# Cross attention in a perceiver block: the 257th key moved from the values product into the output product

## The chip, the cores and the metric

The kernel runs on one core of a Trainium2 chip. Its time is the device time of one execution in microseconds (us); the kernel before took 1149.24 us in the median of three timed runs (1147.43 to 1149.33). The core has a matrix engine (TensorE, "PE" in the profile, with its weight loads as "PEld"), VectorE (DVE), ScalarE (ACT), GpSimd (POOL), and SyncE (SP), which here only issues transfers. Each engine runs its own instructions in order and waits on semaphores that others raise.

## The reference

64 sequences of 32 tokens (width 256) pass through a cross attention on 257 keys each, then a self attention of 32 heads, then a gated feed-forward, each with a layer norm before and a residual after. Only the cross attention is touched:

```python
q_big = apply_rope(einsum(q_hk, w_kc_q));  kv_r = apply_rope(kv_c)      # kv_c: 257 keys of 64
scores = einsum(q_big @ W_qr, kv_r @ W_kr);  attn = softmax(scores)     # 16 heads, 257 keys
ctx_c  = einsum('bhsl,bld->bhsd', attn, kv_r)                           # values: the roped keys
ctx_lat = einsum('bhsd,hkd->bhsk', ctx_c, w_kc_kv)
return ctx_lat @ Wo.T                                                   # 16 heads summed
```

257 is two chunks of 128 keys and one more.

## The kernel before

First the weights are folded: per pair of heads a matrix for the queries, one for the scores (`SM`), and `W2`, the product of the value weights with the output weights, [2 x 64 of a head pair, 256]. TensorE makes them, ScalarE copies them to SBUF, VectorE makes the low parts of those kept in two rounded halves.

The cross attention then goes through 16 tiles of 128 tokens (4 sequences). A tile has 8 steps `p`, numbered `n = 8t + p` through all tiles. Step n works on four things at once:

- TensorE: the scores of item n (`L908`; an item is one sequence and half of the heads), the query product of step n (`L876` to `L878`, three f32r matmuls of 256 columns for each product, 6 of them in an even step and 12 in an odd one), in step 2 the output product of the tile before (`L935`, eight matmuls, the sum over 8 head pairs), the transposes of item n-1's weights (`L943`, and `L944` for the 257th key), a transpose of the reciprocals (`L952`, into `RB`), the values product of item n-2 (`L958` for the 257th key, `L962` for the two chunks), and in even steps the product `L979` that ends the queries (`QT`).
- ScalarE: the copy of `QT`, the exponentials of item n with their sums (`L718`), the copy of the transposed weights (`L724`, `L725` for the 257th key), the copy of `RB` (`L730`).
- VectorE: the context of item n-3 times the reciprocals into `ctxT` (`L1277`, which releases the output product), the maximum over the scores of item n (`L1282`), the rope of the queries (`L1296`, `L1297`, `L1301`), the reciprocals (`L1259`), in step 2 the residual (`L1314`), and in steps 3 to 6 a piece of the layer norm of the tile before.
- GpSimd: the sum that ends the query's rope (`L564`), the reciprocals spread over 64 columns (`L572`), the rope of the keys as columns (`L526`, `L531`) and as rows (`L537`, `L539`). The rows `kvn` carry four blocks a sequence: two chunks and two with the 257th key, in row 0 or row 1, zeros elsewhere.
- SP: the keys and rows of each sequence, `load_keys(m)` when GpSimd has used the buffer two before (`kz_roped`), `load_rows(m)` likewise (`kv_roped`).

The order is written out by hand; nothing is scheduled. Tiles 0 to 3 and 12 to 15 are straight code. Tiles 4 to 11 are a loop (`Fori`) of two rounds of four tiles. The last two tiles make no queries. The self attention that follows is a straight round, a loop of three rounds and a straight round; the feed-forward has a loop of its own.

## Time and profile before

| what | value |
|---|---|
| timed runs, median (range) | 1149.24 us (1147.43 to 1149.33) |
| the profiled execution | 1150.66 us, span 1148.7 us |
| granted TensorE clock, mean | 0.993 |
| TensorE busy | 1106.4 us, 96% |
| VectorE, GpSimd, ScalarE busy | 72%, 58%, 51% |
| DMA | 57.68 MB, 50 GB/s in the mean |

The span is what the profiler sees between the first and the last instruction; the execution's own time lies 2 us above it. The cross attention's tiles begin at about 82 us and end near 622, the self attention ends near 1004. In forty equal slices of 28.7 us:

```profile
PE   6989999999999999999988899999999999999998
DVE  5757767787765777666765888777877879676774
ACT  3425454555454554545554576666666767622221
PEclk8999999999999999999999999999999999999999
```

Each digit is the busy share of a slice in tenths, that of PEclk the granted clock. TensorE is at nine tenths or more in all but the first slices and the end of the cross attention.

### The profile page before, as it was taken

The numbers are of one execution on the slowest core, as the hardware profiler recorded it, in microseconds if no ns is written. First come the engines' busy times: TensorE is split into PE (matmuls) and PEld (weight loads), VectorE is DVE, ScalarE is ACT, GpSimd is POOL, SyncE is SP. The second block draws the span as 40 slices with busy tenths as digits, with TensorE's granted clock in tenths as the row PEclk, the third lists the DMA queues.
The fourth block names the chain that finished last, engine by engine and source line by source line (L and its number), as shares of the span: only waits on it lengthen the run. The fifth ranks groups of instructions, "written<-read, shape, count | busy, mean of one in ns | idle before, by whom it ended". The sixth has DMA issues, their size and how long they took to land. (4 is left out here: it accounts for less than half of the span.)

```text
span 1148.7 us, 28781 instructions
## 1 busy us (share of the span) xinstructions
PE 1106.4 (96%) x9696; PEld 906.5 (79%) x9696; DVE 826.4 (72%) x1949; ACT 587.8 (51%) x1728; POOL 665.0 (58%) x838
## 2 busy tenths in 40 slices
PE   6989999999999999999988899999999999999998
PEld 5857777777777777777756688878878888799998
DVE  5757767787765777666765888777877879676774
ACT  3425454555454554545554576666666767622221
POOL 0258777877766776776884755555544546512221
PEclk8999999999999999999999999999999999999999
DMA  9313122222222222222332100000000000000000
GB/s 330 135 33 93 56 65 66 65 65 57 58 72 59 56 61 66 61 57 75 126 105 72 77 2 2 1 2 1 1 2 1 2 1 2 1 11 10 18 18 19
DMA packets 26561, 57.68 MB, mean 50 GB/s; under 512 B 3136, under 2 KB 7616, under 8 KB 24768
## 3 DMA queue, kind: packets, MB, share of 16 engines
q1 hardware_dynamic: 26432, 55.96, 15.7%
q8 instruction: 81, 1.33, 0.5%
q14 instruction: 48, 0.39, 0.1%
HBM read 53.86 MB, written 2.10 MB: 49 GB/s over the span
## 5 line engine op out<-in xcount | busy, mean ns | idle before, releaser
L876 PE MATMUL ps<-rounded 128*128 128x256 f32 (+1 forms) x1376 | 414.6, 301 | 5.6 <-issue 2.5
L877 PE MATMUL ps<-rounded 128*128 128x256 f32 (+1 forms) x1376 | 391.5, 284 | 0.0
L878 PE MATMUL ps<-rounded 128*128 128x256 f32 (+1 forms) x1376 | 391.5, 284 | 0.0
L876 PEld LDWEIGHTS ps<-rounded 128*128 128x128 f32 x1376 | 259.9, 189 | 74.1 <-issue 68.1
L878 PEld LDWEIGHTS ps<-rounded 128*128 128x128 f32 x1376 | 260.8, 190 | 1.5
L877 PEld LDWEIGHTS ps<-rounded 128*128 128x128 f32 x1376 | 260.6, 189 | 1.4
L564 POOL TENSOR_TENSOR words<-words 128x256 f32<-128x256 f32 (+1 forms) x128 | 128.8, 1006 | 155.4 <-DVE words L1301 153.6
L718 ACT ACTIVATE words<-ps,words 128x257 f32<-128x257 f32 x256 | 119.5, 472 | 160.9 <-DVE words L1282 160.9
L811 ACT COPY words<-ps 32x256 f32<-32x256 f32 x256 | 93.0, 363 | 58.2 <-PE ps L1085 55.9
L1296 DVE TENSOR_TENSOR words<-ps,words 128x256 f32<-128x256 f32 (+1 forms) x128 | 71.2, 556 | 62.7 <-PE ps L878 59.9
L1282 DVE TENSOR_REDUCE words<-ps 128x2 f32<-128x514 f32 x128 | 87.9, 687 | 30.7 <-PE ps L908 30.7
L724 ACT COPY words<-ps 128x512 f32<-128x512 f32 x128 | 75.0, 586 | 64.3 <-PE ps L944 63.1
L681 POOL CAST rounded<-words 128x256 fp32r<-128x256 f32 x64 | 32.0, 500 | 113.4 <-DVE words L1479 113.4
L632 POOL TENSOR_TENSOR words<-words 128x512 f32<-128x512 f32 x64 | 82.4, 1288 | 25.0 <-DVE words L1407 25.0
L908 PE MATMUL ps<-words 64*128 64x257 f32 x512 | 90.7, 431 | 4.3 <-issue 2.8
L640 POOL TENSOR_TENSOR words<-words 128x256 f32<-128x256 f32 x64 | 39.5, 617 | 83.6 <-DVE words L1399 81.9
L943 PE MATMUL ps<-words 128*128 128x128 f32 x512 | 77.7, 274 | 5.7 <-ACT words L725 4.3
L537 POOL TENSOR_TENSOR words<-words 128x512 f32<-128x512 f32 x64 | 82.2, 1284 | 0.0
L1387 DVE TENSOR_TENSOR words<-ps,words 128x768 f32<-128x768 f32 x64 | 52.5, 821 | 40.8 <-PE ps L878 40.8
L962 PE MATMUL ps<-words 128*64 128x128 f32 x1024 | 77.7, 271 | 0.0
L864 ACT ACTIVATE words<-ps 128x256 f32<-128x256 f32 x64 | 24.7, 386 | 101.7 <-PE ps L878 101.6
L526 POOL TENSOR_TENSOR words<-words 128x514 f32<-128x514 f32 x64 | 76.1, 1188 | 0.0
(112 smaller groups left out, 2146.5 us busy)
## 6 DMA issues: line engine op xcount, KB each, us to landing
words<-in_kvT SPq DMA_DIRECT2D x64, 257.0 KB, 2.7
words<-in_kvn SPq DMA_DIRECT2D x64, 256.0 KB, 2.6
words<-in_pairs SPq DMA_DIRECT2D x8, 1024.0 KB, 6.5
words<-in_x SPq DMA_DIRECT2D x2, 1024.0 KB, 9.6
words<-in_qS SPq DMA_DIRECT2D x1, 2048.0 KB, 9.1
words<-in_gu SPq DMA_DIRECT2D x2, 1024.0 KB, 8.8
words<-in_oS SPq DMA_DIRECT2D x1, 2048.0 KB, 8.2
out<-words SPq DMA_DIRECT2D x8, 256.0 KB, 2.1
```

Of the source, the lines that this page charges most:

```text
L537: nc.gpsimd.tensor_tensor(nraw[:, i], nraw[:, i], NCOS, ALU.mult).then_inc(rows_mul, 1)
L564: nc.gpsimd.tensor_tensor(m1[:, u, cols], m1[:, u, cols], m2[:, cols], ALU.add).then_inc(rope_added, 1)
L632: nc.gpsimd.tensor_tensor(rq[:, w % 2, g].rearrange("p (t c s) -> p c t s", c=2, s=32), a1, a2, ALU.add).then_inc(srope_added, 1)
L718: nc.scalar.activation(at[:, i, e], SC(t, p)[:, e], ACT.Exp, bias=nmax[:, i, e:e + 1], accum_out=rsum[:, i, e:e + 1]).then_inc(exp_done, 1)
L811: last = nc.scalar.copy(dst, TRS[32 * b:32 * b + 32].rearrange("p (k c s) -> p k c s", k=4, c=2))
L876: nc.tensor.matmul(o, wh, xh, start=first and j == 0, stop=False)
L877: nc.tensor.matmul(o, wh, xl, start=False, stop=False)
L878: ins = nc.tensor.matmul(o, wl, xh, start=False, stop=last and j == n - 1)
L908: last = nc.tensor.matmul(SC(t, p)[:, e], xq[rows, tp // 2, half, 4 * (tp % 2) + b], KT[rows, b], start=True, stop=True)
L943: nc.tensor.transpose(TR[:, e, c * P:(c + 1) * P], at[:, 1 - i, e, c * P:(c + 1) * P], ident)
L962: last = nc.tensor.matmul(CX[64 * e:64 * e + 64, :], kvn[:, slot, c], aT[:, i, e, c * P:(c + 1) * P], start=False, stop=c == LC - 1)
L1282: nc.vector.reduce_max(nmax[:, i], SC(t, p), AX.X, negate=True).then_inc(mx_ready, 1)
```

## The change

A query's share of the 257th key does not need the values product: its weight (already divided by the sum) times the key's roped values times `W2` is a term that can be added to the output product. The key's values through the weights depend on the sequence and the head only.

- **Made once.** SP loads the 257th row of all 64 sequences and its table row (`klraw`, `klcos`), GpSimd ropes them (`kl`), TensorE transposes them (`LKT`), ScalarE lays them out block-diagonally (`klT`). In the odd steps of tile 0 TensorE makes `LK` = `klT` x two pairs of `W2` (512 columns), ScalarE copies it to `gs`, SP saves it to DRAM (`save_last`). Later SP loads for each tile its 64 rows (4 sequences x 16 heads) of 256 into `gl` (`load_last`).
- **In each item.** GpSimd multiplies the 257th column of the exponentials with the reciprocals into `aw` (2 elements a partition). The transpose `L944`, the copy `L725` and the matmuls `L958` go; the rows `kvn` shrink from four blocks to two, their loads and GpSimd's work on them too.
- **Once a tile.** GpSimd spreads `aw` over 64 columns (`ax`), TensorE turns it with a constant (`AX_`, 32 columns) in step 1, VectorE masks it to one row per sequence and head (`ae`) in step 2, and TensorE adds `ae` x `gl` to the output product as a ninth matmul.
- **Loops.** The tile loop, SP's loop and the self attention's loop are written out.

The core of the diff:

```diff
@@ x_tiles @@
-            with eng.Fori(0, 2) as h:
-                for tp in range(4):
-                    for p in range(XP):
-                        step(4 * h + 4 + tp, p, True, True, True, tp, 2 * h + 2 + tp // 2)
+            for t in range(4, NT - 4):
+                for p in range(XP):
+                    step(t, p, True, True, True, t % 4, t // 2)
@@ s_tiles @@
-            with eng.Fori(0, NF // 2 - 1) as h:
-                for par in (1, 0):
-                    for r in range(2 * SU):
-                        step(2 * h + 2 - par, r, True, True, par)
+            for u in range(1, NF - 1):
+                for r in range(2 * SU):
+                    step(u, r, True, True, u % 2)
@@ SP @@
+            sp.dma_start(klraw[0:64], a["kvn"][:, 0, LC]).then_inc(ld_l, 16)
+            sp.dma_start(klcos[0:64], a["ncos"][0:1, LC].to_broadcast([64, P])).then_inc(ld_l, 16)
...
+            def save_last(k):
+                sp.wait_ge(g_evac, k + 1)
+                sp.dma_start(glast.rearrange(...)[:, :, 2 * k:2 * k + 2], gs[:, k % 2]...).then_inc(g_saved[k % 2], 16)
+            def load_last(t):
+                if t == 0:
+                    sp.wait_ge(g_saved[0], 32)
+                    sp.wait_ge(g_saved[1], 32)
+                if t > 1:
+                    sp.wait_ge(op_done, t - 1)
+                sp.dma_start(gl[64 * (t % 2):64 * (t % 2) + 64], glast[t]).then_inc(ld_g[t % 2], 16)
...
-            with sp.Fori(1, 29) as j:
-                load_keys(2 * j + 2, 0)
-                load_rows(2 * j + 1, 1)
-                load_keys(2 * j + 3, 1)
-                load_rows(2 * j + 2, 0)
+            for m in range(4, 60):
+                if m in (6, 7, 8, 9):
+                    save_last(m - 6)
+                load_keys(m, m % 2)
+                load_rows(m - 1, (m - 1) % 2)
+                if m == 9:
+                    load_last(0)
+                    load_last(1)
+                if m > 9 and m % 4 == 1:
+                    load_last((m - 5) // 4)
@@ GpSimd, step @@
+                    nc.gpsimd.tensor_tensor(aw[:, 4 * b + half:4 * b + half + 3:2], at[:, i, :, L - 1], rinv[:, i],
+                                            ALU.mult).then_inc(aw_ready, 1)
+                if has_a and p == 7:
+                    pool.wait_ge(aw_ready, n + 1)
+                    nc.gpsimd.tensor_tensor(ax, aw...., OWNP...., ALU.mult).then_inc(ax_ready, 1)
@@ ScalarE, step @@
-                    nc.scalar.copy(aT[:, 1 - i], TR[:, :, 0:LC * P])
-                    nc.scalar.copy(aTlast[0:2, 1 - i], TR[0:2, 0, LC * P:]).then_inc(tr_evac, 1)
+                    nc.scalar.copy(aT[:, 1 - i], TR).then_inc(tr_evac, 1)
...
+                if is_tile(t, 0) and i:
+                    act.wait_ge(g_done, p // 2 + 1)
+                    if p > 4:
+                        act.wait_ge(g_saved[p // 2 % 2], 16)
+                    nc.scalar.copy(gs[:, p // 2 % 2], LK).then_inc(g_evac, 1)
@@ TensorE, step @@
-                        last = nc.tensor.matmul(OPX, ctxT[:, pr], W2[:, pr], start=pr == 0, stop=pr == XP - 1)
-                    last.then_inc(op_done, 1)
+                        nc.tensor.matmul(OPX, ctxT[:, pr], W2[:, pr], start=pr == 0, stop=False)
+                    pe.wait_ge(ae_ready, t)
+                    pe.wait_ge(ld_g[1 - tp % 2], 16 * ((t + 1) // 2))
+                    own = slice(64 * (1 - tp % 2), 64 * (1 - tp % 2) + 64)
+                    nc.tensor.matmul(OPX, ae[own], gl[own], start=False, stop=True).then_inc(op_done, 1)
...
-                    last = nc.tensor.transpose(TR[0:2, 0, LC * P:], at[:, 1 - i, :, L - 1], ident)
...
+                    if p == 1:
+                        pe.wait_ge(ax_ready, t)
+                        nc.tensor.matmul(AX_[own], ax.rearrange("p a g -> p (a g)"), SAME, start=True, stop=True)
...
-                    for e in range(2):
-                        nc.tensor.matmul(CX[64 * e:64 * e + 64, :], kvn[:, slot, LC + e], aTlast[:, i],
-                                         start=True, stop=False)
...
+                if is_tile(t, 0) and i:
+                    nc.tensor.matmul(LK, klT, W2[:, p - 1:p + 1]...., start=True, stop=True).then_inc(g_done, 1)
@@ VectorE, step @@
+                    if p == 2:
+                        nc.vector.tensor_tensor(ae[own]...., AX_[own]...., OWNB[own]...., ALU.mult).then_inc(ae_ready, 1)
                     nc.vector.tensor_tensor(dst, CX.rearrange("p (g s) -> p g s", g=4), ...).then_inc(cx_evac, 1)
```

On TensorE, from the output product (step 2 of a tile) to the end of the queries' product. Before; `L944` and `L958` belong to the 257th key, `L935` is the output product:

```order
L935 MATMUL ps<-words 128x256 [waits q_ready,cx_evac]
L935 MATMUL ps<-words 128x256 x7
L943 MATMUL ps<-words 128x128 [waits tr_evac,exp_done]
L943 MATMUL ps<-words 128x128 x3
L944 MATMUL ps<-words 2x128
L952 MATMUL ps<-words 128x128 [waits cx_evac,rwide_ready]
L958 MATMUL ps<-words 64x128 [waits kv_roped,tr_evac]
L958 MATMUL ps<-words 64x128
L962 MATMUL ps<-words 64x128 x4
L979 MATMUL ps<-words 64x256 [waits op_evac,q_ready,rope_added]
L979 MATMUL ps<-words 64x256 x3
```

Now, from the transposes of step 1 on; `L1027` are the transposes, `L1040` is `AX_`, `L1047` the values product, `L1016` and `L1020` the output product with its ninth term. The rows of the query product between the two fences are left out:

```order
L1027 MATMUL ps<-words 128x128 [waits tr_evac,exp_done]
L1027 MATMUL ps<-words 128x128 x3
L1035 MATMUL ps<-words 128x128 [waits cx_evac,rwide_ready]
L1040 MATMUL ps<-words 64x32 [waits ax_ready]
L1047 MATMUL ps<-words 64x128 [waits tr_evac]
L1047 MATMUL ps<-words 64x128 x3
L989 MATMUL ps<-words 128x257 [waits exp_done]
L989 MATMUL ps<-words 128x257
```

```order
L1016 MATMUL ps<-words 128x256 [waits q_ready,cx_evac]
L1016 MATMUL ps<-words 128x256 x7
L1020 MATMUL ps<-words 128x256 [waits ld_g0,ae_ready]
L1027 MATMUL ps<-words 128x128 [waits tr_evac,exp_done]
L1027 MATMUL ps<-words 128x128 x3
L1035 MATMUL ps<-words 128x128 [waits cx_evac,rwide_ready]
L1047 MATMUL ps<-words 64x128 [waits kv_roped,tr_evac]
L1047 MATMUL ps<-words 64x128 x3
```

The transpose and the two matmuls of the 257th key are gone from each item, `AX_` stands before step 1's values, and the ninth matmul waits for a load (`ld_g0`) and for `ae`.

On VectorE, steps 1 and 2 of a tile: before (the rope of step 1's queries, reciprocals, the copy `L1277` that releases the output product, the maximum):

```order
L1297 TENSOR_TENSOR words<-ps,words 64x512
L1301 TENSOR_TENSOR words<-ps,words 64x512
L1259 RECIPROCAL words<-words 128x2 [waits rwide_ready,exp_done]
L1277 TENSOR_TENSOR words<-ps,words 128x4x32 [waits rb_evac,av_done]
L1282 TENSOR_REDUCE words<-ps 128x2 [waits sc_done]
L1296 TENSOR_TENSOR words<-ps,words 128x256 [waits qt_done,rope_added,qb_done]
```

and now, where `L1376` is `ae`, `L1380` the copy and `L1385` the maximum:

```order
L1400 TENSOR_TENSOR words<-ps,words 64x512
L1404 TENSOR_TENSOR words<-ps,words 64x512
L1355 RECIPROCAL words<-words 128x2 [waits aw_ready,exp_done]
L1376 TENSOR_TENSOR words<-ps,words 64x128 [waits rb_evac,av_done]
L1380 TENSOR_TENSOR words<-ps,words 128x4x32
L1385 TENSOR_REDUCE words<-ps 128x2 [waits sc_done]
L1399 TENSOR_TENSOR words<-ps,words 128x256 [waits qt_done,rope_added,qb_done]
```

`ae` stands between the reciprocals and the copy; the rest keeps its place.

On SP's queue, the loop of the loads before, with keys (`L472`) and rows (`L476`) in turn:

```order
L484 UNCONDITIONAL_BRANCH
L484 ISA
L472 ISA [waits kz_roped]
L472 DMA words<-in_kvT 128x514
L476 ISA [waits kv_roped]
L476 DMA words<-in_kvn 128x512
```

and the same place now, written out, around the first `load_last` (`L524`; `L515` is `save_last`, `L503` are keys, `L507` rows):

```order
L515 DMA last_keys<-words 2x64x512 [waits g_evac]
L503 DMA words<-in_kvT 128x514 [waits kz_roped]
L507 DMA words<-in_kvn 128x256 [waits kv_roped]
L524 DMA words<-last_keys 64x256 [waits g_saved1,g_saved0]
L524 DMA words<-last_keys 64x256
L503 DMA words<-in_kvT 128x514 [waits kz_roped]
L507 DMA words<-in_kvn 128x256 [waits kv_roped]
L503 DMA words<-in_kvT 128x514 [waits kz_roped]
```

The two first `load_last` stand behind the ninth sequence's rows, `load_rows(8)`, and its wait `kv_roped`.

## Rows read from the trace of the kernel before

**Rows 1.** Stages: start:end and length, busy us (instructions) of PE, PEld, DVE, ACT, POOL; clock, DMA share, GB/s.

```profile
75.40:79.00 3.60, 3.60 (x23) 2.54 (x24) 0.89 (x2) 0.37 (x1) 3.52 (x4) 1.00 0.25 46
120.50:154.70 34.20, 34.20 (x300) 26.57 (x299) 24.84 (x62) 17.87 (x62) 25.94 (x34) 1.00 0.22 65
325.80:364.40 38.60, 35.80 (x300) 27.73 (x299) 24.87 (x62) 17.97 (x62) 25.92 (x34) 0.96 0.21 59
353.80:357.30 3.50, 3.49 (x15) 2.76 (x16) 1.27 (x4) 1.02 (x4) 0.14 (x1) 0.51 0.04 11
364.40:398.60 34.20, 34.20 (x300) 26.57 (x299) 24.46 (x62) 17.42 (x61) 24.80 (x33) 1.00 0.23 61
567.50:594.90 27.40, 22.64 (x195) 15.67 (x195) 17.60 (x42) 14.82 (x57) 25.19 (x28) 1.00 0.44 145
```

**Rows 2.** Timeline of PE's weight loads in one even step: start us, length us, what, idle before.

```profile
302.98 0.08 PEld L944 LDWEIGHTS ps<-words 128*2 128x2 f32 x1
303.08 0.14 PEld L952 LDWEIGHTS ps<-words 128*128 128x128 f32 x1
303.39 0.20 PEld L958 LDWEIGHTS ps<-words 128*64 128x64 f32 x4 [0.17 <-issue]
303.56 0.47 PEld L962 LDWEIGHTS ps<-words 128*64 128x64 f32 x8
304.00 0.68 PEld L979 LDWEIGHTS ps<-words 128*64 128x64 f32 x8
305.06 0.30 PEld L908 LDWEIGHTS ps<-words 64*128 64x128 f32 x4 [0.39 <-issue]
```

**Rows 3.** Timeline of ScalarE in the same step.

```profile
304.16 0.20 ACT L718 ACTIVATION_READ_ACCUMULATOR words<-ps,words 128x1 f32 x1
...
304.72 0.25 ACT L725 COPY words<-ps 2x128 f32<-2x128 f32 x1
```

**Rows 4.** Timeline of PE and DVE up to tile 1's step 2.

```profile
117.38 0.28 PE L878 MATMUL ps<-rounded 128*128 128x256 f32 x1
...
119.90 0.27 DVE L1277 TENSOR_TENSOR words<-ps,words 128x128 f32<-128x128 f32 x1
...
120.50 3.62 PE L935 MATMUL ps<-words 128*128 128x256 f32 x16
123.96 0.27 PE L943 MATMUL ps<-words 128*128 128x128 f32 x1
```

**Rows 5.** Timeline of POOL and SP: the start of the tiles, then tile 1's step 2.

```profile
80.27 1.26 POOL L564 TENSOR_TENSOR words<-words 128x512 f32<-128x512 f32 x1 [1.26 <-DVE words L1301]
...
124.08 1.28 POOL L537 TENSOR_TENSOR words<-words 128x512 f32<-128x512 f32 x1
125.44 0.73 POOL L539 TENSOR_TENSOR words<-words 128x256 f32<-128x256 f32 x1
126.34 0.33 SPq L476 DMA_DIRECT2D words<-in_kvn  x1
```

**Rows 6.** Timeline of PE: its long waits.

```profile
75.36 1.08 PE L979 MATMUL ps<-words 128*64 128x256 f32 x8 [2.82 <-POOL words L564]
...
85.63 0.70 PE L908 MATMUL ps<-words 64*128 64x257 f32 x4 [0.82 <-POOL words L531]
...
353.81 1.21 PE L908 MATMUL ps<-words 64*128 64x257 f32 x4 [2.79 <-issue]
...
755.18 0.38 PE L876 MATMUL ps<-rounded 128*128 128x256 f32 x1 [1.23 <-issue]
```

**Rows 7.** Timeline of PE in the last but one tile.

```profile
578.71 0.63 PE L943 MATMUL ps<-words 128*128 128x128 f32 x4 [0.52 <-ACT words L725]
```

**Rows 8.** DMA issues: KB each, median us from issue to landing.

```profile
words<-in_kvn SPq DMA_DIRECT2D x64, 256.0 KB, 2.6
...
out<-words SPq DMA_DIRECT2D x8, 256.0 KB, 2.1
```

**Rows 9.** Groups by line: count, busy us, mean ns, idle before.

```profile
L572 POOL COPY words<-words 128x128 f32<-128x128 f32 x128 | 40.4, 316 | 12.5 <-DVE words L1259 12.4
```

98 lines of the change are left out of this document (86 added, 12 removed).

## The prediction

> **What bounds the kernel now.** I read the page's busy shares first: TensorE is busy for 96% of the span, VectorE 72%, GpSimd 58%, ScalarE 51%, and of the chain that ended last 40% of the span lie on TensorE, 2% on the next engine. Such a share is a mean, so I cut the span into stages. In a tile of the cross attention TensorE is busy for all 34.20 us of 34.20 [rows 1]; only two places of this stage differ. The tile that holds the loop's return takes 38.60 us, and the last two tiles, which have no queries to make, are busy for only 22.64 of 27.40 us [rows 1]. So in fourteen tiles a TensorE instruction taken away is time taken away, in two it is not that simple, and elsewhere (self attention, feed-forward) the arithmetic of the change does nothing. TensorE's time is read as slots: from one weight load to the next. Durations of single matmuls overlap and would count twice.
>
> **The change, part by part** (negative is a gain).
>
> 1. The 257th key leaves each of 128 items. The removed transpose (L944) has the slot from 302.98 to 303.08; read to a hundredth and with its neighbours' I take 0.11 us. The values product runs from 303.39 to 304.00 in three equal pairs, of which L958 is one: 0.20 us. Together 0.31 us an item [rows 2]. The bounds are 0.27 (L944 at 0.10, L958's slot read as 303.39 to 303.56, 0.17) and 0.33. In fourteen full tiles: 112 x 0.31 = -34.7 us (-30.2 at the low bound).
>
> 2. In the last two tiles TensorE waits for ScalarE's copy L725 before it may write the next transposes, 0.52 us at a time [rows 7]. L725 itself (0.25 us [rows 3]) goes, and so does the 0.31 of TensorE; the loop between the two engines passes each of them once in about two items. (0.25 + 0.31) / 2 = 0.28 an item, 16 items: -4.5 us. Bounds: 0 if VectorE's maximum sets the pace, -9 if both counted in every item.
>
> 3. One term more in each output product. The eight matmuls of 256 columns take 120.50 to 123.96, 0.433 us each [rows 4]; the ninth has as many columns, fewer rows do not shorten it. The matmul AX_ of 32 columns is not in the trace; its nearest row is the 2-column transpose's slot of 0.11, from nothing to 0.2. (0.433 + 0.11) x 16 = +8.7 us.
>
> 4. Made once, in tile 0: four matmuls LK of 512 columns, twice 0.433 each, and one transpose: +3.6 us on a full TensorE. Their four copies (512 columns on ScalarE) lie in an engine that is half idle, and the next q product that shares the bank is about three microseconds behind; cost taken 0, at most a whole LK each, 3.5.
>
> 5. VectorE gets `ae` just ahead of the copy L1277 that releases the output product. From the last product of step 1 (L878 at 117.38, whose result VectorE takes 0.3 us later) VectorE reaches the end of L1277 at 120.17, TensorE reaches the output product at 120.50: 0.33 us to spare [rows 4]. In that stretch TensorE loses 0.31 and gains 0.11, VectorE gains `ae`, priced like L1277 (0.27; 0.2 to 0.4). 0.33 - 0.20 - 0.27 leaves a wait of about 0.15, with the semaphore 0.2: +2.6 us for 13 tiles (0 to +5).
>
> 6. GpSimd gets `aw` in each item (2 elements) and `ax` once a tile, and its row work is halved: L537 (1.28) and L539 (0.73) lose half, 1.0 us in two items [rows 5]. A GpSimd copy of 128 elements costs 0.32 [rows 9], so `aw` is at most that, 0.6 in two items: GpSimd does not get busier. Cost 0. The wait AX_ has for `ax` is covered by a whole step: GpSimd makes it at the end of the tile before, in the step before.
>
> 7. The loops. TensorE stands still for 2.79 us at the return of the tile loop [rows 6] and then runs at half clock, 0.51 granted for 3.5 us. The whole is the difference of the tiles, 38.6 - 34.2 = 4.4 us [rows 1]. The loop of the self attention returns twice with 1.23 us idle at full clock [rows 6]. Written out: -4.4 - 2.5 = -6.9 us. Tile 1 to 2 (from 120.50) is straight code already and takes the same 34.20 as a looped one (from 364.40) [rows 1], so more code costs nothing that shows. The feed-forward loops stay.
>
> 8. A new wait. In tile 1's step 2 the ninth term needs `load_last(0)`, and the order shows it on SP's queue behind `load_rows(8)`, which waits for GpSimd's rows of step 2 of the very same tile. Before, TensorE would reach the ninth term at 123.96 [rows 4]. GpSimd starts those rows at 124.08 [rows 5]; with `aw` twice (0.3) and both instructions halved they end near 125.4, the row load is issued at 125.6, `load_last(0)` some 0.35 later, and it lands 2.1 to 2.6 us after issue [rows 8]. That is 128.0 to 128.6: a wait of 4.0 to 4.6, less what GpSimd catches up; I take 4.0 (bounds 2.5 and 6). Behind the waiting matmul everything of TensorE is queued, VectorE's residual waits for it too, so nothing covers it. Then the clock: after the 2.79 us stop it stood at 0.51 for 3.5 us, which cost 4.4 - 2.8 = 1.6; after the stop of 2.82 before L979 at 75.36 it stayed at 1.00 [rows 1, 6]. This stop is longer than both, so I take 1.6. Together +5.6 us. For all later tiles `load_last(t)` is issued a whole tile (32 us) ahead of its use and costs nothing.
>
> The Trainium skill, "TensorE: Matmul & The Clock Gate", section "Loop structure matters more than you think", says that a long DMA wait inside a stream of matmuls lets the clock fall to half. By that rule the new wait costs its 4.0 and the 1.6; without it 4.0 alone, and the sum would be 1.6 better. The trace agrees at the loop's return and does not at 75.36.
>
> 9. The start. Step 1's scores wait 0.82 us for GpSimd's L531 [rows 6]. GpSimd now does three small products first (some 0.9 us, inside the 1.26 us it idles later, before L564 at 80.27 [rows 5]) and saves 1.0 on the first rows: -0.8 us (0 to -0.8).
>
> Sum: -34.7 - 4.5 + 8.7 + 3.6 + 2.6 - 6.9 + 5.6 - 0.8 = -26.4 us. The span of 1148.7 becomes 1122.3, the profiled execution's 1150.66 becomes 1124.3. That execution was 1.4 us above the median of the timed runs, 1149.24; measured from the median the forecast is 1122.8 us.
>
> **Rivals.**
>
> A. Another engine takes up part of the gain. The scores of a step need ScalarE's exponentials of the step before: these end at 304.36, the scores' weights load at 305.06, 0.7 us to spare [rows 2, 3]. That chain starts at the product of an odd step, and until then TensorE passes two rounds of transposes and values, so it gets 0.62 earlier. For it: what is spared is used up to 0.1, and the layer norm's steps sit in that stretch of VectorE. Against it: 0.1 is still left, and ScalarE loses L725 there. If it falls short by 0.3 in the two such pairs a tile, 14 tiles: 8 us less gain, 1131.
>
> B. The new wait isn't there or is short (the load lands before the eight matmuls end), and the clock stays up: 5.6 us more gain, 1117; with AX_ (1.8) and the wait for `ae` (2.6) free too, 1113. For it: one stop of 2.8 us did leave the clock alone. Against: the queue's order.
>
> C. Slower than before. The wait of point 8 stands in every tile: either `load_last(t)` arrives late each time since SP is held by its wait for `op_done`, or `ae` is late by two steps. Then each of 16 output products stops for 4.0 us and runs 1.6 at half clock, 5.6 x 15 = +84, so 1207; it decides from (26.4 + 5.6) / 16 = 2.0 us of stop a tile. Against it: the order puts that load a tile ahead, and `op_done(t-1)` is given at step 2 of the tile before.
>
> D. The written-out code starves the sequencers. Nothing in straight tiles 1 to 3 speaks for it; at 1 us a tile it would give 1139.
>
> **How the numbers follow.** The forecast with its unknown terms has 0.62, A 0.14, B 0.13, D 0.04, C 0.04, anything else, equal or slower, 0.03. The forecast's own terms give 1118 to 1128; reaching half into A and B, the range is 1115 to 1132, and leaves out about 0.17. A change of 0.2% is 2.3 us, which is about what a measurement of this kernel tells from none. From the cases: the forecast, A, B and D are faster by more, 0.93; within it 0.02; slower, C and a part of the rest, 0.05.
>
> **What would show it.** Right: full tiles of 32.3 us (34.2 - 8 x 0.31 + 0.54 + 0.2) with TensorE still busy throughout; no idle row "issue" near the return of either loop; one stop of 3 to 5 us at the ninth term of tile 1, released by a DMA, with a granted clock near 0.5 behind it; the last two tiles some 4 us shorter together. Wrong: an idle row before the scores released by ScalarE in every tile (A), tiles of 31.8 us and no stop (B), a stop in each tile (C), TensorE idle by issue inside tiles (D).

## The result and the profile after

The changed kernel takes 1139.72 us (median of 4 runs, 1138.74 to 1141.09) against 1148.45 us (4 runs, 1147.43 to 1149.33) beside it: ratio 0.991, 95% interval 0.9895 to 0.9925. It is faster by 8.7 us; the forecast was 1122.8 in a range of 1115 to 1132, so the sign was right and the size was a third of what was said. The profiled execution took 1140.06 us with a span of 1138.3, against 1150.66 and 1148.7: -10.4 us, and this is the sum to be explained.

The engine shares on the page of after:

```profile
PE 1095.7 (96%) x9129; PEld 879.6 (77%) x9129; DVE 828.0 (73%) x1969; ACT 567.5 (50%) x1606; POOL 635.4 (56%) x985
```

The shares read as they did before. The stages tell more. This is the view by stages of after (start:end, length, busy us and instructions of PE, PEld, DVE, ACT, POOL, then clock, DMA share, GB/s); it answers to [rows 1].

```profile
121.00:161.50 40.50, 35.93 (x262) 26.07 (x262) 24.96 (x63) 16.26 (x54) 24.34 (x43) 0.92 0.18 49
161.50:194.50 33.00, 32.97 (x262) 24.59 (x262) 24.38 (x63) 15.94 (x53) 22.60 (x42) 1.00 0.19 51
194.50:227.80 33.30, 33.08 (x263) 24.59 (x262) 25.01 (x63) 16.26 (x54) 24.40 (x43) 1.00 0.18 51
558.20:586.50 28.30, 24.03 (x158) 15.46 (x158) 18.06 (x43) 13.92 (x49) 24.48 (x40) 0.88 0.37 124
586.50:615.40 28.90, 25.11 (x172) 18.54 (x173) 12.79 (x37) 12.12 (x41) 13.07 (x22) 0.88 0.13 44
129.00:135.00 6.00, 6.00 (x27) 3.52 (x27) 0.71 (x2) 1.23 (x3) 0.00 (x0) 0.50 0.02 4
```

The first row is tile 1, the next two a pair of full tiles, then the last two tiles, and last the six microseconds behind the new wait. A stage runs from one output product to the next (L935 before, L1016 after). The table sets what the prediction's own terms give for each stage beside what the traces show. The terms' column was worked out afterwards from the recorded terms and sums to the recorded -26.4; the measured one sums to -10.4.

| stage | by the terms | measured |
|---|---|---|
| start to the first output product | +0.3 | +0.5 (120.5 to 121.0) |
| tile 1 | +3.9 | +6.3 (34.2 to 40.55) |
| eleven full tiles, loop return apart | -19.1 | -11.2 (34.21 to 33.03 and 33.32 in turn, the last 33.40) |
| return of the tile loop | -4.4 | -4.4 |
| tile 13 | -1.7 | -0.5 (32.0 to 31.5) |
| last two tiles | -3.4 | +3.2 (27.4 + 26.6 to 28.3 + 28.9) |
| everything behind | -2.0 | -4.3 |

Three stages carry the miss: full tiles, tile 1, the last two tiles. One row of each shows what stands there. First the timeline of TensorE at the ninth term of tile 1 (start us, us, line, what, idle before it):

```profile
128.99 1.19 PE L1020 MATMUL ps<-words 64*128 64x256 f32 x2 [4.31 <-DMA words<-last_keys]
...
577.17 0.30 PE L1035 MATMUL ps<-words 128*128 128x128 f32 x1 [1.54 <-DVE words L1380]
579.30 1.09 PE L1027 MATMUL ps<-words 128*128 128x128 f32 x4 [0.20 <-ACT words L794]
```

The new wait is there, 4.31 us long, and the clock of 0.50 lasts from 128.3 to 135.2, not the 3.5 us of the loop's return. The last two rows are from the last but one tile: behind 1.54 us of idling the clock is at 0.50 from 578.9 to 585.7, and once more from 606.2 to 613.0. Then TensorE's weight loads, the output product first, and behind it a step with the layer norm's pieces; read the distance from start to start:

```profile
227.84 3.32 PEld L1016 LDWEIGHTS ps<-words 128*128 128x128 f32 x16 [0.45 <-DVE words L1380]
231.49 0.29 PEld L1020 LDWEIGHTS ps<-words 64*128 64x128 f32 x2 [0.33 <-issue]
232.12 0.42 PEld L1027 LDWEIGHTS ps<-words 128*128 128x128 f32 x4 [0.33 <-issue]
232.50 0.14 PEld L1035 LDWEIGHTS ps<-words 128*128 128x128 f32 x1
...
205.71 0.46 PEld L1027 LDWEIGHTS ps<-words 128*128 128x128 f32 x4
206.30 0.14 PEld L1035 LDWEIGHTS ps<-words 128*128 128x128 f32 x1
```

Three new gaps stand in these lines. The output product waits 0.45 us for VectorE; in the tiles between it waits 0.17, and that is why the tiles alternate. The ninth term, 64 rows high between matmuls of 128 rows, has an idle 0.33 us in front and another behind: from 227.84 to the transposes' second load group the product, the ninth term and the transposes take 3.65 + 0.63 + 0.38 = 4.66 us, where the kernel before took 3.35 + 0.55 = 3.90. That is 0.76, not 0.433. And in the step at 205.71 the four transposes hold 0.59 us until L1035 starts, where they took 0.43 before.

### The profile page after: what moved, and what is told of

It is laid out like the page before. It is cut to its first block and busy times, and to the rows that moved or that the text cites. A ratio compares the mean times of both kernels' runs of the same rounds, so it can differ in the third digit from the quotient of the medians.

```text
span 1138.3 us, 26320 instructions
## 1 busy us (share of the span) xinstructions
PE 1095.7 (96%) x9129; PEld 879.6 (77%) x9129; DVE 828.0 (73%) x1969; ACT 567.5 (50%) x1606; POOL 635.4 (56%) x985
## 3 DMA queue, kind: packets, MB, share of 16 engines
q8 instruction: 70, 1.15, 0.4%
## 5 line engine op out<-in xcount | busy, mean ns | idle before, releaser
L958 PE MATMUL ps<-rounded 128*128 128x256 f32 (+1 forms) x1376 | 391.4, 284 | 0.0
L958 PEld LDWEIGHTS ps<-rounded 128*128 128x128 f32 x1376 | 260.9, 190 | 1.3
L616 POOL TENSOR_TENSOR words<-words 128x256 f32<-128x256 f32 (+1 forms) x128 | 128.6, 1005 | 171.9 <-DVE words L1404 171.0
L1385 DVE TENSOR_REDUCE words<-ps 128x2 f32<-128x514 f32 x128 | 87.6, 685 | 23.8 <-PE ps L989 23.6
L701 POOL TENSOR_TENSOR words<-words 128x512 f32<-128x512 f32 x64 | 82.4, 1289 | 24.3 <-DVE words L1516 24.2
L1047 PE MATMUL ps<-words 128*64 128x128 f32 x1024 | 88.2, 289 | 0.0
L1027 PE MATMUL ps<-words 128*128 128x128 f32 x512 | 79.8, 279 | 6.3 <-ACT words L794 4.8
L1400 DVE TENSOR_TENSOR words<-ps,words 64x256 f32<-64x256 f32 (+1 forms) x128 | 71.6, 559 | 1.7
```

What stands on the lines that cost most here:

```text
L616: nc.gpsimd.tensor_tensor(m1[:, u, cols], m1[:, u, cols], m2[:, cols], ALU.add).then_inc(rope_added, 1)
L701: nc.gpsimd.tensor_tensor(rq[:, w % 2, g].rearrange("p (t c s) -> p c t s", c=2, s=32), a1, a2, ALU.add).then_inc(srope_added, 1)
L958: nc.tensor.matmul(o, wh, xl, start=False, stop=False)
L1027: last = nc.tensor.transpose(TR[:, e, c * P:(c + 1) * P], at[:, 1 - i, e, c * P:(c + 1) * P], ident)
L1047: last = nc.tensor.matmul(CX[64 * e:64 * e + 64, :], kvn[:, slot, c], aT[:, i, e, c * P:(c + 1) * P], start=c == 0, stop=c == LC - 1)
L1385: nc.vector.reduce_max(nmax[:, i], SC(t, p), AX.X, negate=True).then_inc(mx_ready, 1)
```

## The experiments

Each was timed beside the kernel before, and its ratio is to that kernel. "After" means the changed kernel.

### The removal alone

e6_before_256 and e10_straight_256 take the 257th key's work out of the kernel before, the second with the loops written out too (in both the 257th key's values are missing from the result); e5_before_straight writes out the loops alone.

```diff
-                    nc.scalar.copy(aTlast[0:2, 1 - i], TR[0:2, 0, LC * P:]).then_inc(tr_evac, 1)
-                    last = nc.tensor.transpose(TR[0:2, 0, LC * P:], at[:, 1 - i, :, L - 1], ident)
-                        nc.tensor.matmul(CX[64 * e:64 * e + 64, :], kvn[:, slot, LC + e], aTlast[:, i], ...
```
```diff
-            with eng.Fori(0, 2) as h:
-                for tp in range(4):
+            for t in range(4, NT - 4):
```

> The kernel before, with its tile loop and its loop of self attention written out on every engine except SP, whose loops stay; nothing else. Theory (the loop returns cost what the traces of the two kernels show: 4.4 us at 353.8 to 357.3 and the sparse stretch around it, 2 x 1.9 us in self attention): minus 7 to 9 us, 0.992 to 0.994 of before; no interval of 38.6 us between output products is left, all are 34.2. Rival (straight code starves the sequencers): 34.2 us of a tile grow and the sum is at or above the kernel before.

Measured: 1141.43 us, ratio 0.9923 (0.991 to 0.9937), -8.7 us. All tiles are 34.2 us long, and straight code starves nothing. The prediction's rival D is out, and its -6.9 for the loops was a little low: the two returns of self attention gave 3.7 us in after's trace (distance of the unit around the return 7.54 to 5.74 and 7.65 to 5.73), not 2.5.

> The kernel before without what the 257th key costs in each step: its transpose (L944), its two matmuls (L958) and ScalarE's small copy (L725) are gone, its loads stay. The 257th key's values are left out of the result. It measures the removal by itself. Theory 1 (the price that the prediction used, 0.31 us an item, comes back whole because TensorE is the bound in a full tile): tiles go from 34.2 to 31.7 to 31.9; in 112 items that is 33 to 35 us: 1113 to 1117, 0.969 to 0.973. Theory 2 (part of it is turned into waits for VectorE's copy of the values product and ScalarE's copies, as the waits of 0.16 and 0.26 us in the changed kernel say): 0.24 to 0.28 an item, tiles of 32.0 to 32.3, 1118 to 1122. In both the granted clock may fall to 0.50 once or twice in the last two tiles, 3.4 us lost each time, which would take 3 to 7 us off the gain.

Measured: 1130.78 us, ratio 0.9841 (0.9824 to 0.9859): 19.4 us where either theory wanted 28 or more, or 21 with the falls of the clock that it allowed for. By stages it is two things. Full tiles are 32.2 us, theory 2's number. But the loop returns got dearer. The tile with the return of the tile loop is 6.0 us longer than its neighbours (38.25 to 32.27) and not 4.4, and the clock is at 0.50 in it for 6.9 us and not 3.4. These are TensorE's waits from 600 us to the end:

```profile
PE ps L875 <- issue: 5.0, 2, 2.6
PE ps L876 <- issue: 3.7, 2, 2.1
```

and the same view of the kernel before, where the longest wait at a return is 1.3 us:

```profile
PE ps L876 <- issue: 2.5, 2, 1.3
```

The two returns stop TensorE for 2.6 + 2.1 and 2.4 + 1.7 us instead of 1.2 and 1.3, and at both the clock falls (for 3.4 and 6.9 us); the tail, from the last output product on, is 8.4 us longer (535.6 against 527.2), though nothing in it was edited. Whether that belongs to the removal needed a kernel without loops:

> The kernel before with both edits of the two runs before it: tile loop and loop of self attention written out, and the 257th key's transpose, two matmuls and small copy gone (its values are left out of the result). It is the removal without its new term, free of what loop returns do. Theory (the removal gives 2.0 us a full tile, not 2.48: instructions of 0.57 us a tile had covered waits for VectorE's copy to cx in steps 2, 4 and 6, which now show): tiles of 32.1 to 32.3, the last three 30.4, 26.7 and 25.1, first output product at 118; in all 1141.4 less 29 to 31: 1110 to 1113, 0.966 to 0.968 of before; the 8.4 us that the tail of the run with loops had lost are back. Rival (the tail's loss belongs to the removal and not to the loop returns): 1118 to 1121.

Measured: 1112.15 us, ratio 0.9664 (0.9649 to 0.9679); the tail's loss is gone (523.7 us from the last output product on), and the theory holds. Only the last but one tile is 27.25 us and not 26.7, with the clock at 0.50 from 554.2 to 561.0. One full tile:

```profile
182.80:214.90 32.10, 32.08 (x260) 24.33 (x259) 24.61 (x62) 16.23 (x54) 25.85 (x34) 1.00 0.24 66
```

So the removal gives 34.21 - 32.10 = 2.11 us a tile (2.0 in the run with loops), and 8 x 0.31 = 2.48 was too much. The slots are gone as priced: the values product takes 0.20 to 0.21 less, the transposes' pair 0.11. What comes back are short waits in steps 4 and 6. The weight loads of step 6 in this kernel:

```profile
200.21 0.46 PEld L940 LDWEIGHTS ps<-words 128*128 128x128 f32 x4
200.90 0.14 PEld L948 LDWEIGHTS ps<-words 128*128 128x128 f32 x1 [0.23 <-issue]
```

L948 is the transpose that writes RB, and it needs VectorE's copy to cx (`cx_evac`). From 200.21 to 200.90 are 0.69 us for 0.43. The 0.31 us that left each item had been the cover for that copy; the next run tests this.

### What holds the copy to cx up

e11_norm_late was built on e7_all (below). In the cross attention's steps the pieces of the next layer norm go behind the maximum:

```diff
                 norm(0)
+                norm(1)
+                norm(2)
...
-                norm(1)
                 if has_a and p:
                     reciprocals()
...
-                norm(2)
-                norm(3)
```

> The kernel of the four edits together, with one more: in the cross attention steps VectorE's three pieces of the next layer norm stand behind the maximum, no longer one there, one ahead of the reciprocals and one behind them; nothing is left out. Theory (pieces of 0.15 to 0.21 us between the rotation and the copy to cx make that copy late in steps 4 and 6, where the transposes' slot is 0.59 and 0.70 for 0.43): both slots fall to 0.43 to 0.50 and the tiles from 32.5 to 32.2; 1121.9 less 3 to 5: 1117 to 1119. Rival 1 (the rotation is pushed back by the same pieces, so the copy comes no earlier): tiles 32.4 to 32.6, 1121 to 1123. Rival 2 (the pieces wait for one another in a row and hold VectorE up by more than their own time): slower, 1124 to 1130.

Measured: 1119.34 us, ratio 0.9727 (0.9713 to 0.974) against 0.9757 (0.9743 to 0.977) of e7_all. VectorE of after in step 4 (its copy is L1380):

```profile
204.74 0.68 DVE L1404 TENSOR_TENSOR words<-ps,words 64x512 f32<-64x512 f32 x1
205.45 0.18 DVE L1280 BATCH_NORM_AGGREGATE words<-words 128x2 f32<-128x6 f32 x1
205.55 0.13 DVE L1355 RECIPROCAL words<-words 128x2 f32<-128x2 f32 x1
205.78 0.15 DVE L1282 TENSOR_SCALAR words<-words 128x1 f32<-128x1 f32 x1
205.89 0.29 DVE L1380 TENSOR_TENSOR words<-ps,words 128x128 f32<-128x128 f32 x1
```

and the same step of e11_norm_late (its copy is L1378):

```profile
196.31 0.68 DVE L1411 TENSOR_TENSOR words<-ps,words 64x512 f32<-64x512 f32 x1
197.03 0.17 DVE L1360 RECIPROCAL words<-words 128x2 f32<-128x2 f32 x1
197.11 0.27 DVE L1378 TENSOR_TENSOR words<-ps,words 128x128 f32<-128x128 f32 x1
```

From the start of the rotation's last piece to the start of the copy it is 1.15 us in the first and 0.80 in the second. TensorE's slot falls from 0.59 to 0.44 in this step (197.27 to 197.71) and from 0.70 to 0.43 in step 6, and full tiles from 32.5 to 32.25. That is less than the two slots give, since the values product behind them has an idle 0.17 us in front again. The mechanism is shown: two layer norm pieces of 0.15 to 0.18 us stood between the rotation and a copy that TensorE reaches just in time. In the last two tiles this kernel is slower than e7_all, 27.76 and 27.58 us against 27.11 and 26.06: the clock is at 0.50 there from 560.1 to 566.9 and from 587.4 to 590.8.

### `ae` ahead of the copy

```diff
-                    if p == 2:                      # between the reciprocals and the copy to cx
-                        nc.vector.tensor_tensor(ae[own]..., AX_[own]..., OWNB[own]..., ALU.mult)
...                                                  # copy to cx, maximum
+                if p == 2 and has_prev:
+                    nc.vector.tensor_tensor(ae[own]..., AX_[own]..., OWNB[own]..., ALU.mult)
```

> The changed kernel with one edit in VectorE's program: in step 2 `ae` is made behind the copy CX to cx and the maximum, no longer between the reciprocals and the copy; nothing is left out. Theory 1 (the 0.50 us by which step 2's slot of the product grew is the wait for the copy, which `ae`, 0.29 to 0.33 us, holds up): the slot comes back to within 0.25 us of the 0.72 of the kernel before, minus 0.25 to 0.45 us in each of 15 tiles: 1133 to 1136. Rival (the copy is late because the values product ends late or the reciprocals run late, so the order on VectorE changes only who is waited for; and `ae` then comes late for the ninth term): under 1 us in all, 1139 to 1140, with a new wait for `ae` of 0.2 us or more ahead of the ninth term.

Measured: 1134.45 us, ratio 0.9869 (0.9854 to 0.9884). Full tiles 32.86 (33.18 before the edit); the wait ahead of the output product is gone:

```profile
226.90 3.32 PEld L1016 LDWEIGHTS ps<-words 128*128 128x128 f32 x16
```

No new wait for `ae` shows: the ninth term starts 3.65 us behind the product, as before. So `ae` cost 0.32 us a tile where the prediction took 0.2. It names 11 x 0.32 = 3.5 us of the 6.3 that the span lost. Another 2.9 is the last tile, 26.02 us for 28.89, where the second fall of the clock is missing; a shorter one comes behind it instead (626.6 to 630.0), and the stretch behind the last output product is 1.2 us longer. That part is not the edit's doing as far as the runs show.

### The height of the ninth term

```diff
-                    nc.tensor.matmul(OPX, ae[own], gl[own], start=False, stop=True)
+                    nc.tensor.matmul(OPX, ae, gl[:, 1 - tp % 2], start=False, stop=True)   # rows 64.. are zero
```

> The changed kernel with the ninth term as a matmul over 128 rows and no longer over 64: gl has two slots in rows 0 to 63 and zeros in rows 64 to 127, ae likewise; the sum is the same. Theory 1 (the 0.63 us of the ninth term, against 0.43 of each other matmul of 512 columns, and part of the longer transpose behind it, come from the change from 128 rows to 64 and back): its slot falls to 0.43 to 0.45 and the waits of 0.33 us marked as issue on both sides shrink; minus 0.2 to 0.35 us in each of 16 tiles: 1134 to 1137. Rival (the idle time belongs to the change of operands or to the semaphore, whatever the height): slot 0.60 or more, 1139 to 1140.

Measured: 1132.81 us, ratio 0.9856 (0.984 to 0.9871). The weight loads of the output product:

```profile
229.26 3.32 PEld L1018 LDWEIGHTS ps<-words 128*128 128x128 f32 x16 [0.18 <-DVE words L1383]
232.60 0.41 PEld L1023 LDWEIGHTS ps<-words 128*128 128x128 f32 x2
233.03 0.58 PEld L1030 LDWEIGHTS ps<-words 128*128 128x128 f32 x4
233.58 0.14 PEld L1038 LDWEIGHTS ps<-words 128*128 128x128 f32 x1
```

Twice as many rows, and it is shorter: 3.34 + 0.43 + 0.55 = 4.32 us against 4.66, and both idles of 0.33 are gone. Full tiles are 32.70 us, 0.48 less than 33.18: 0.34 here, and the rest from the wait ahead of the product, which is now 0.18 in every tile where it had been 0.45 and 0.17 in turn. The prediction's 0.433 is right for a matmul of equal height; the other 0.34 is the change from 128 rows to 64 and back. The rows of before had shown such a price: the scores (L908, `64*128`) stand there with `[0.39 <-issue]` [rows 2], the only matmuls of 64 rows in that step. The Trainium skill, "TensorE: Matmul & The Clock Gate", section "Step-by-step: what each phase is for", says that a weight load is pulled ahead of running matmuls when their row groups don't conflict or when it goes to the background weight buffer. That alone doesn't explain the idles, since neighbours of full height share all their rows and show none; the runs show the price and not the cause.

### The store behind the new wait

```diff
+                if m == 9:
+                    load_last(0)
+                    load_last(1)
                 load_keys(m, m % 2)
                 load_rows(m - 1, (m - 1) % 2)
-                if m == 9: ...
```

> The changed kernel with one edit in SP's program: in tile 1 the loads of the stored 257th rows (two load_last) are issued right behind the last save_last, ahead of load_keys and load_rows of the ninth block of rows, and no longer behind them; nothing is left out. Theory 1 (the wait of TensorE for `words<-last_keys`, 4.31 us at 124.68, is for a transfer that was issued late, and the granted clock of 0.50 from 129.0 to at least 135 is that wait's after-effect): the rows land 2.5 to 5 us earlier, the wait shrinks to under 1.5 us and the clock stays above 0.50 for most of the 6 us behind it; 1139.7 falls by 5 to 7 us, to 1133 to 1135. Rival 1 (the wait is gone but the clock falls there anyway, from the sparse stretch before it): minus 3 to 4 us, 1136. Rival 2 (the transfer waits for the store that writes last_keys, not for its place in the queue): no gain, 1139 to 1140.

Measured: 1136.91 us, ratio 0.9892 (0.9876 to 0.9908), an interval that overlaps the changed kernel's; in the trace the wait is 4.54 us, as long as ever. (Two of the five executions took 1139.6 and 1140.1 at a mean granted clock of 0.988 and 0.987, three 1136.6 to 1136.9 at 0.992: a fall of the clock came in some and not in others.) My theory fell and rival 2 stands. SP's waits between 90 and 135 us:

```profile
SPq L521 <- DMA last_keys<-words: 7.5, 1, 7.5
```

and SP's timeline:

```profile
118.52 0.49 SPq L515 DMA_DIRECT2D last_keys<-words  x1
126.56 1.15 SPq L524 DMA_DIRECT2D words<-last_keys  x2
```

The last store of the 257th keys' products is waited for 7.5 us, while a load of the same size lands in 2.6 [rows 8]. The prediction had looked at the queue's order and never asked how long the store takes. Its path is there all the same, in after's trace:

```profile
126.21 0.33 SPq L507 DMA_DIRECT2D words<-in_kvn  x1
126.74 1.15 SPq L524 DMA_DIRECT2D words<-last_keys  x2
```

SP issues the loads right behind the rows that the prediction had named (it said 125.6 and 126.0), and no wait for the store shows. With the store alone in the way they go out at 126.56, so the two holds end at about the same time, and taking one away gains nothing. While the store runs the DMA share is 0.13 of 16 engines, which is two (view by stages of the same kernel):

```profile
120.00:122.00 2.00, 2.00 (x13) 1.67 (x12) 1.97 (x7) 0.82 (x4) 1.95 (x4) 1.00 0.13 28
```

The store's access pattern begins with `e`, of two values. The Trainium skill, "DMA: Bandwidth & Descriptors", section "Rules for kernel authors", says that a transfer whose outermost dimension is smaller than 16 stays on at most that many engines. The share of 0.13 agrees. e8_split_first makes two transfers of each store, with 64 outermost, and keeps the new order:

```diff
-                sp.dma_start(glast...[:, :, 2 * k:2 * k + 2], gs[:, k % 2]...).then_inc(g_saved[k % 2], 16)
+                for e in range(2):
+                    sp.dma_start(glast...[e, :, 2 * k:2 * k + 2], gs[64 * e:64 * e + 64, k % 2]...)
```

> The changed kernel with each store of gs to last_keys issued as two transfers, one for each half of the rows of gs (128 KB each), and with the loads of tiles 0 and 1 issued right behind the last of them, as in the run where only the order was changed. Theory (the last store is the long part: issued at 118.5 it was waited for until 126.56 with a DMA share of 0.13, two of 16 engines, since its outermost index has two values; two transfers with 64 as the outermost count are spread over more engines): the stores take 1.5 to 3.5 us, the rows of tile 0 have landed before 124.7, the wait of 4.3 us in front of the ninth term and the clock of 0.50 behind it are gone: tile 1 goes from 40.6 to 33 to 34 us, 1139.7 to 1131 to 1134. Rival 1 (the store takes 7.5 us because of its small pieces in DRAM or because it queues behind the loads of other rows): the wait stays at 3 to 4.5 us and the time at 1137 to 1140. Rival 2 (wait gone, clock falls anyway): 1134 to 1136.

Measured: 1131.17 us, ratio 0.9829 (0.9815 to 0.9842), 9 us better than the changed kernel. The view by stages: two microseconds in the middle of the store, then tile 1, then the last two tiles.

```profile
120.00:122.00 2.00, 2.00 (x20) 1.32 (x16) 1.96 (x6) 0.56 (x2) 0.55 (x1) 1.00 0.76 237
...
122.00:155.30 33.30, 33.06 (x263) 24.62 (x262) 25.00 (x63) 16.26 (x54) 24.34 (x43) 1.00 0.20 55
...
552.00:579.70 27.70, 21.36 (x158) 13.74 (x158) 18.01 (x44) 13.81 (x49) 23.89 (x37) 1.00 0.37 127
579.70:605.80 26.10, 22.29 (x173) 16.12 (x174) 12.86 (x37) 12.12 (x41) 13.78 (x25) 1.00 0.14 49
```

The share is 0.76, the store is waited for 1.8 us and not 7.5, tile 1 is a full tile like the others and the clock stays up. Tile 1 is settled: 40.55 - 33.33 = 7.2 us for the wait of 4.3 and what the clock did behind it, 2.9. The new order is needed too, as far as the trace shows: the rows for which the loads had stood in line go out at 127.25 here, and TensorE reaches the ninth term at 125.65. The split alone was not run.

### The clock in the last two tiles

```diff
+                        for _ in range(4):
+                            nc.tensor.transpose(ps[:, 2 * (n % 2), 0:P], ident, ident)
```

> The changed kernel with four transposes more in each step of the last two tiles, of the identity into a bank of scores that nobody reads any more, where the query projection stood in the other tiles; they add work and take none away. Theory 1 (the last two tiles lose their gain because TensorE has so little to do there that the granted clock falls, 0.50 around 579 to 586 and 607 to 614, each some 7 us long): the clock in both stretches stays at 1.00, the two tiles go from 28.3 and 28.9 us to 25.5 to 27 each; 1139.7 falls to 1134 to 1137. Rival (the two tiles are paced by the chain exponential, transposes, copies and values product on ScalarE and VectorE, and TensorE's clock is only a companion): the clock may stay up, the tiles stay within 0.5 us of 28.3 and 28.9 or grow by the added 0.11 us a transpose; 1139 to 1146.

Measured: 1138.91 us, ratio 0.9912 (0.9896 to 0.9928), no difference from after. The two tiles:

```profile
558.40:586.70 28.30, 25.99 (x190) 18.18 (x190) 18.05 (x43) 13.91 (x49) 24.06 (x38) 0.94 0.38 125
586.70:613.20 26.50, 24.37 (x193) 18.22 (x194) 12.82 (x37) 12.12 (x41) 13.56 (x24) 1.00 0.15 48
```

The second fall is gone and the first half as long (579.0 to 582.4); the last tile is 2.4 us shorter, the one before it is not. In e8_split_first, with those tiles untouched, both falls were missing too, so this run doesn't show that added work prevents them. e12_after asked how much of it is chance:

> The changed kernel itself once more, on the chip of the two runs beside it, to tell what of the granted clock's falls belongs to the kernel and what to the single execution. Theory (they belong to the kernel's stretches of waits): falls of about 6.8 us again behind the wait in tile 1 and in both of the last tiles; ratio 0.990 to 0.992. Rival (where the clock falls in the last tiles depends on small shifts in time, as it stayed up there in three of the variants without any edit in those tiles): at least one of the three falls is missing or half as long in this profile, and the ratio is still 0.989 to 0.992.

Measured: 1140.45 us, ratio 0.9915 (0.9901 to 0.9928). The falls come again in the same places: 128.6 to 135.4, 579.1 to 586.0, 606.4 to 613.3, and the two tiles are the same (28.30 and 28.80 us), here the first:

```profile
558.60:586.90 28.30, 24.11 (x158) 15.38 (x158) 18.06 (x43) 13.92 (x49) 24.49 (x40) 0.88 0.37 124
```

So the two traces of one kernel agree, though the five executions of e1_load_first show that this need not hold for each; and whether the same instructions bring a fall differs between kernels that differ only elsewhere. Comparing after with e8_split_first, whose last tiles are the same code, the two falls cost (28.30 + 28.89) - (27.65 + 26.03) = 3.5 us together, half of what half clock would cost a TensorE that is always busy: it waits there anyway. Nor was e8_split_first free of them; the clock fell there from 624.7 to 628.1, just behind these tiles, and the stretch behind the last output product is 1.2 us longer than in after. (Its first output product comes 1.0 us later, at 122.0; the cause of that is open.) The filler was tried once more on the best kernel:

> The kernel of the five edits together, with the four added transposes a step in the last two tiles (identity into a bank of scores that nobody reads; work is added, none is taken away). In the profile without them the granted clock was 0.50 from 560.5 to 566.5 and from 587.6 to 590.6, 4.5 us lost. Theory (the falls come from how little TensorE has to do there, and work put into the gaps keeps the clock up): both falls gone or halved, 1119.3 less 2 to 4.5: 1115 to 1117. Rival (where the clock falls there is set by the timing of the single kernel, and filler moves it as any edit does; the added 0.44 us a step lengthens the tiles where TensorE is not idle): 1118 to 1121.

Measured: 1118.43 us, ratio 0.9726 (0.9711 to 0.9741), the same as without (0.9727). In the trace it halves one fall, removes the other and wins 1.1 us in the last tile. It isn't worth having; what exactly lets the clock fall there stays open.

What sets the pace of the last two tiles can be read in the traces. ScalarE of before, then ScalarE and VectorE of after, in one item each:

```profile
580.67 0.58 ACT L724 COPY words<-ps 128x512 f32<-128x512 f32 x1
581.14 0.25 ACT L725 COPY words<-ps 2x128 f32<-2x128 f32 x1
581.29 0.25 ACT L730 COPY words<-ps 128x128 f32<-128x128 f32 x1
...
571.57 0.58 ACT L794 COPY words<-ps 128x512 f32<-128x512 f32 x1
572.04 0.28 ACT L799 COPY words<-ps 128x128 f32<-128x128 f32 x1
572.43 0.29 DVE L1380 TENSOR_TENSOR words<-ps,words 128x128 f32<-128x128 f32 x1 [0.32 <-ACT words L799]
572.64 0.68 DVE L1385 TENSOR_REDUCE words<-ps 128x2 f32<-128x514 f32 x1
573.36 0.48 ACT L788 ACTIVATE words<-ps,words 128x257 f32<-128x257 f32 x1 [1.03 <-DVE words L1385]
```

The loop runs through ScalarE's exponentials and its two copies, VectorE's copy to cx (L1380) and its maximum (L1385), and back to the exponentials; TensorE has no part in it, as e4_filler's rival had it. An item takes 2.82 us before (transposes at 578.71, 581.53 and 584.35) and 2.70 after (569.60, 572.30, 575.00). L725 gave back its slot of 0.15 us, from 581.14 to 581.29, and not its length of 0.25, and the copy behind it became 0.03 longer.

### All of it together

e7_all has the split store and early loads, `ae` behind the maximum, and the wide ninth term.

> The changed kernel with four edits together: stores of gs in two transfers and the loads of tiles 0 and 1 right behind them; `ae` behind the copy to cx and the maximum; the ninth term over 128 rows. Nothing is left out. Theory (the shortfall of the changed kernel is these, plus clock falls that a denser stretch avoids, and they add up): tiles of 32.3 to 32.6, tile 1 within 1 us of the others, the last two tiles 27.3 and 26.0: 1116 to 1122, 0.972 to 0.977 of before. Rival (the parts share one resource, VectorE's chain from the reciprocals to the copy, so that they don't add up): tiles of 32.7 or more, 1124 to 1128.

Measured: 1121.91 us, ratio 0.9757 (0.9743 to 0.977). Tiles are 32.5 us, the last two 27.1 and 26.1, the clock is at 1.00 throughout them. In full tiles `ae` gave 0.32 alone, the wide term 0.48 alone and both together 0.67, since both shorten the wait ahead of the output product. With the layer norm's pieces moved as well (e11_norm_late) the kernel stands at 0.9727, 31 us under the kernel before and 21 under the changed one.

## Why the prediction was right or wrong

The forecast missed by 16 us of 26, and no single step carries it. Three steps failed: the share of the last two tiles (point 2), the price of the ninth term (point 3) and the full return of the removed slots (point 1); and the falls of the clock in the last two tiles had no term at all.

Point 1, the removal, was right in mechanism and mis-sized. Each slot of 0.31 us did go, but the full tile gives back 2.11 us and not 2.48. The prediction's rival A named this kind of loss, and looked for it at ScalarE's exponentials; it sits at VectorE's copy to cx in steps 4 and 6.

Point 2, the last two tiles, failed. It had TensorE's 0.31 us and L725's 0.25 in one loop and took half of their sum, 0.28 an item. The loop does not pass TensorE, and L725 counts in it with its slot of 0.15: an item got 0.12 shorter, and in the run of the removal with loops the two tiles gained 2.1 us, 0.13 an item, for 4.5 forecast. The 0.52 us `<-ACT words L725` on which the point rested [rows 7] were idle time of an engine that did not set the pace; they grew to 0.60 when TensorE had less to do. On top of that come the two falls of the clock, 3.5 us, for which the prediction had nothing, and the dearer ninth term, 0.7. Without the falls (e8_split_first) the two tiles are 53.7 us against 54.0 before; with them they are 3.2 longer.

Point 3, the ninth term, failed in the sentence "fewer rows do not shorten it". Here they lengthen it: 0.76 us for 0.433, since its neighbours have 128 rows. The term AX_ was right, 0.10 for 0.11.

Points 4 and 9 were right: the first output product came 0.5 us later than before (0.3 by the terms), and the wait of 0.82 us for GpSimd is gone from after's trace.

Point 5, `ae`, had the right wait at the right place, 0.32 us in the mean for 0.2, inside its bounds; it is uneven, 0.45 and 0.17 in turn.

Point 6 was right: GpSimd is busy for 56% of the span, less than before, and TensorE waits nowhere for `aw` or `ax`.

Point 7 was right for the tile loop (4.4) and low by 1.2 for self attention. The stretch behind the tiles gained another 1.2 by luck: before has a clock of 0.50 from 640.6 to 644.0, in the first unit of the self attention, and after has not. The prediction did not see that fall.

Point 8 forecast 4.0 for the wait and 4.31 came. The path that it named is in the trace, but the store's 7.5 us end at about the same time and would have made TensorE wait without it (4.54 in e1_load_first): the number needed only one of the two, and the other was not looked at. The clock's part was mis-sized, 1.6 for 2.9 us, as the fall lasted 6.9 us and not 3.5. The Trainium skill's rule that the prediction cited ("TensorE: Matmul & The Clock Gate", "Loop structure matters more than you think") held here: the stop was followed by half clock. The stop of 2.82 us near the start, which the prediction used as evidence against, left the clock up in after but not in e5_before_straight, e7_all or e10_straight_256 (0.50 for 3.4 us near 76), with the same instructions around it, and in e3_wide_term it was followed by 6.8 us of it. So one stop of this length that left the clock alone was weak evidence.

One slip of arithmetic: the formula for a full tile gives 34.2 - 2.48 + 0.54 + 0.2 = 32.46, and the text said 32.3. The sum does not use it. The tile came to 33.18. With `ae` and the height mended (e7_all) it is 32.5, near the formula's number in part by luck: it gets less from the removal and pays nothing for `ae`.

In full tiles the miss is 0.37 for waits uncovered, 0.34 for the height and 0.12 for `ae`, 0.83 a tile, of which 0.72 shows since the waits overlap. Over eleven tiles that is 7.9 of the 16.0 us; 6.6 lie in the last two tiles, 2.4 in tile 1, 1.2 in tile 13 and 0.2 ahead of them, and the stretch behind gave 2.3 back, half by the loops and half by the fall that stayed away.

## What to carry to other kernels

When an instruction leaves a full engine, subtract its slot, and then ask in each step what the engine reaches next and how long the other engine's result has been ready; where that is less than the slot, the difference is a new wait. In a stage where no engine is full, follow one item around until the loop closes: only what stands in the loop counts there, and by its slot. Compare a new matmul's height with its neighbours' and look in the trace for the idle time that such a switch already has. And for a transfer on which a wait hangs, estimate the transfer before the queue: its length, and how many engines its outermost dimension lets it use.

## What the runs showed of the hardware

- A matmul of 64 rows between matmuls of 128 rows cost 0.34 us more than one of 128 rows with half of them zero (4.66 against 4.32 us for the same stretch).
- A store of 256 KB whose pattern starts with a dimension of 2 was waited for 7.5 us at a DMA share of 0.13; as two transfers with 64 outermost it was waited for 1.8 us, the share reaching 0.76 (0.13 in e1_load_first, 0.76 in e8_split_first).
- A loop's return is no constant: taking instructions out of the tile loop made the two returns of self attention longer, from 1.2 and 1.3 us of idling to 4.6 and 4.1, with nothing edited there, and its own from 4.4 to 6.0 with the clock's part. With the loops written out it was gone; why it came is open.
- From 74 us to the end of the self attention every fall of the clock to 0.50 lasted about 3.4 or 6.9 us. The falls repeated to within 0.3 us in a second trace of the changed kernel, but not in every execution of a kernel (mean granted clock 0.987 to 0.992 in e1_load_first), and they came or stayed away for the same instructions when something elsewhere had changed.
